# Channel-major x and output, scans of two states, and 1 MB adding DMAs in a selective-scan and sign-weight FFN layer

### What does this kernel compute?

```python
# L0_attn_x: (16, 2048, 2048) fp32; R = 128, N = 16; FFN hidden 8192
def attn(x):                                  # x is the normalized input
    xz = einsum('btd,rd->btr', x, W_xproj)    # -> delta_r (128), B (16), C (16)
    delta = softplus(einsum('btr,dr->btd', delta_r, W_dt) + b_dt)
    dA = exp(delta[..., None] * -exp(A_log))  # 16 states for each channel
    Bu = delta[..., None] * B[:, :, None, :] * x[..., None]
    # over t:  h = dA_t * h + Bu_t ;  y_t = sum over states of h * C_t
    return y + x * D_param
def ffn(x):
    hidden = relu(einsum('bsd,hd->bsh', x, sign(up_weight)) * up_scale)
    return einsum('bsh,dh->bsd', hidden, sign(down_weight)) * down_scale * output_scale
xn = layernorm(x)
out = x + attn(xn) + ffn(xn)
```

### Which lines change?

x is also handed in as `xt`, channel-major, and the output is written channel-major, so that the fp32 transposes, `ps_z`, `dx` and `f` go away. `x + D * xn` is one VectorE operation, `acc` is added to it by two GpSimd additions, and the FFN result is added from PSUM by one VectorE operation. Bu, the scan and the product each treat two states, 1024 columns, in one instruction. The scan starts at zero: the first dA column of each state is set to zero, and in tiles with a carried state the first Bu column is written by ScalarE as `u*B + dA*state`. The products of states 4 to 15 are gathered in groups of four states (1 MB) in two buffers, and from the second tile on each group is added into `acc` by one DMA, one after the other. Three banks take the FFN results where two did.

```diff
-LA = 4
-LB = 4
+LB = 3
+NFB = 3
 NWR = 4
 NLD = 3
...
-        w_t = sb("w_t", [128, 3 * 2 * TT], F32)
-        acc = sb("acc", [128, 2 * 4 * TT], F32)
-        Bu = sb("Bu", [128, LB * TT], F32)
+        w_t = sb("w_t", [128, 2 * 2048], F32)
+        acc = sb("acc", [128, 2 * 2048], F32)
+        Bu = sb("Bu", [128, LB * 1024], F32)
...
-        ps_h = pst("ps_h", [128, LA * 512], F32)
-        ps_f = pst("ps_f", [128, 2 * 512], F32)
+        ps_h = pst("ps_h", [128, 2 * 1024], F32)
+        ps_f = pst("ps_f", [128, NFB * 512], F32)
         ps_m = pst("ps_m", [128, 512], F32)
-        ps_z = pst("ps_z", [128, 512], F32)
...
-            m_free = z_free = (s_ev0, 16)
+            m_free = (s_ev0, 16)
             for h in range(H_LO, H_HI):
-                s, o = divmod(h + 28, 32)
...
-                s, o = divmod(h - 43, 32)
-                if o == 0 and 0 <= s < STEPS:
-                    if s < NDC:
...
-                for s in f_trans_at.get(h, ()):
-                    pe.wait_ge(s_f, s + 1)
-                    pe.wait_ge(*z_free)
...
+                        act.wait_ge(s_delta, s + 1)
+                        act.activation(dA0[:, (s % 2) * N:(s % 2 + 1) * N],
+                                       negA[:, c * N:(c + 1) * N], AF.Exp,
+                                       scale=dslot(s)[:, 0:1]).then_inc(s_dA0, 1)
 
...
-                s, o = divmod(h - 13, 32)
-                if o == 0 and 0 <= s < STEPS:
-                    act.wait_ge(s_xc[s % 2], 16 * (s // 2 + 1))
...
                 P, o = divmod(h + 5, 4)
-                if o == 0 and 0 <= P < NPOS // 2:
-                    s, n = divmod(2 * P, N)
-                    if n == 0:
-                        act.wait_ge(s_delta, s + 1)
+                if o == 0 and 0 <= P < NP + 2:
                     if P >= 2:
                         act.wait_ge(s_w, P - 1)
-                        if carries((P - 2) // 128):
-                            act.wait_ge(s_st, carry_no(2 * (P - 2) + 1))
+                    if P >= 2 and carries((P - 2) // 128):
+                        col = 2 * (P - 2) % (NDC * N)
+                        act.copy(st[:, col:col + 2],
+                                 by_state(pair_bank(P - 2))[:, :, TT - 1]).then_inc(s_st, 1)
+                        act.wait_ge(s_st, carry_no(P - 2))
+                if o == 0 and 0 <= P < NP:
+                    s, j = divmod(P, PPS)
+                    if j == 0:
+                        act.wait_ge(s_delta, s + 1)
                     for e in range(2):
-                        a = (2 * P + e) % LA
-                        col = (s % NDC) * N + n + e
-                        act.activation(ps_h[:, a * 512:(a + 1) * 512], dslot(s), AF.Exp,
+                        col = 2 * P % (NDC * N) + e
+                        act.activation(pair_bank(P)[:, e * TT + 1:(e + 1) * TT],
+                                       dslot(s)[:, 1:TT], AF.Exp,
                                        scale=negA[:, col:col + 1]).then_inc(s_dA, 1)
+                    act.copy(by_state(pair_bank(P))[:, :, 0], cv_sb[:, 3:5]).then_inc(s_dA, 1)
+                    if s // NDC % SEQ:
+                        k, c = divmod(s, NDC)
+                        if j == 0:
+                            act.wait_ge(s_u, s + 1)
+                            act.wait_ge(s_cp, carried_steps(s))
+                        if c == 0 and j in (0, 4):
+                            act.wait_ge(s_bct[j // 2], 16 * (k + 1))
+                        for e in range(2):
+                            n = 2 * j + e
+                            o = P % LB * 1024 + e * TT
+                            act.activation(Bu[:, o:o + 1], bct[:, n * TT:n * TT + 1], AF.Identity,
+                                           scale=uslot(s)[:, 0:1],
+                                           bias=dA0[:, (s % 2) * N + n:(s % 2) * N + n + 1]
+                                           ).then_inc(s_put, 1)
 
...
-                    elif is_last_down(m):
-                        s = f_step(m)
-                        c = s % NDC
...
-                g, o = divmod(h, 2)
-                if o == 0 and 0 <= g < NPOS:
-                    s, n = divmod(g, N)
+                P, o = divmod(h, 4)
+                if o == 0 and 0 <= P < NP:
+                    s, j = divmod(P, PPS)
                     k, c = divmod(s, NDC)
-                    dve.wait_ge(s_dA, g + 1)
-                    dve.wait_ge(s_Bu, g + 1)
-                    first = 0.0
+                    b = P % LB
+                    dve.wait_ge(s_dA, 3 * P + 3)
+                    dve.wait_ge(s_Bu, P + 1)
                     if k % SEQ:
-                        dve.wait_ge(s_st, carry_no(g - 256))
-                        first = st[:, c * N + n:c * N + n + 1]
-                    a, b = g % LA, g % LB
-                    bank = ps_h[:, a * 512:(a + 1) * 512]
-                    dve.tensor_tensor_scan(bank, bank, Bu[:, b * TT:(b + 1) * TT], first,
+                        dve.wait_ge(s_put, N * (carried_steps(s) - 1) + 2 * j + 2)
+                    bank = pair_bank(P)
+                    dve.tensor_tensor_scan(bank, bank, Bu[:, b * 1024:(b + 1) * 1024], 0.0,
                                            ALU.mult, ALU.add).then_inc(s_scan, 1)
-                    if n % 2:
-                        i = n // 2 % 3
-                        if n < 4:
...
+                    if j < 2:
+                        to = aslot(s)[:, j * 1024:(j + 1) * 1024]
+                        if j == 0 and s >= 2:
+                            dve.wait_ge(s_y, s - 1)
+                    else:
+                        i = j // 2 - 1
+                        to = gslot(s, i)[:, j % 2 * 1024:(j % 2 + 1) * 1024]
+                        if j % 2 == 0 and 3 * s + i >= 2:
+                            dve.wait_ge(*group_free(3 * s + i - 2))
+                    if c == 0 and j in (0, 1, 4):
+                        if k == 0:
+                            dve.wait_ge(s_bct[{0: 1, 1: 3, 4: 5}[j]], 16)
+                        elif j != 1:
+                            dve.wait_ge(s_bct[{0: 1, 4: 3}[j]], 16 * (k + 1))
+                    dve.wait_ge(s_scan, P + 1)
+                    dve.tensor_tensor(to, bank, bct[:, (16 + 2 * j) * TT:(18 + 2 * j) * TT],
+                                      ALU.mult).then_inc(s_w, 1)
+
+                s, o = divmod(h - 26, 32)
+                if o == 0 and 0 <= s < STEPS:
+                    c = s % NDC
+                    dve.wait_ge(s_xc[s % 2], 16 * (s // 2 + 1))
+                    dve.wait_ge(s_xt[s % 2], 16 * (s // 2 + 1))
+                    dve.scalar_tensor_tensor(tslot(s), xslot(s), dpar_sb[:, c:c + 1], tslot(s),
+                                             ALU.mult, ALU.add).then_inc(s_t, 1)
+
+                s, o = divmod(h - 33, 32)
                 if o == 0 and 0 <= s < NDC:
                     dve.wait_ge(s_w, 8 * s + 8)
-                    dve.wait_ge(*added(s, 11))
-                    dve.tensor_tensor(aslot(s), aslot(s), w_t[:, 0:4 * TT],
+                    dve.wait_ge(s_padd, 4 * s + 4)
+                    dve.tensor_tensor(aslot(s), aslot(s), gslot(s, 2), ALU.add).then_inc(s_acc0, 1)
+                    dve.wait_ge(s_acc0, 2 * s + 1)
+                    a = aslot(s)
+                    dve.tensor_tensor(a[:, 0:1024], a[:, 0:1024], a[:, 1024:2048],
                                       ALU.add).then_inc(s_acc0, 1)
 
-                s, o = divmod(h - 47, 32)
-                if o == 0 and 0 <= s < STEPS:
-                    dve.wait_ge(s_zT, s + 1)
-                    dve.wait_ge(s_xz, 16 * (s + 1))
-                    dve.tensor_tensor(xz[:, :], xz[:, :], ps_z[:, :],
-                                      ALU.add).then_inc(s_zadd, 1)
-
                 for s in o_add_at.get(h, ()):
-                    dve.wait_ge(s_fT, s + 1)
+                    c = s % NDC
+                    m = s // NDC * UPT + NJ + 4 * c + 3
+                    b = turn[m] % NFB
+                    dve.wait_ge(s_mm, m + 1)
                     dve.wait_ge(s_zf[s % 2], 16 * (s // 2 + 1))
-                    dve.tensor_tensor(zslot(s), zslot(s), ps_z[:, :],
-                                      ALU.add).then_inc(s_oadd, 1)
...
+                s, o = divmod(h + 17, 32)
                 if o == 0 and 0 <= s < STEPS:
                     pool.wait_ge(s_delta, s + 1)
                     pool.wait_ge(s_xc[s % 2], 16 * (s // 2 + 1))
-                    if s:
-                        pool.wait_ge(s_Bu, 16 * s)
-                    pool.tensor_tensor(u_t[:, :], dslot(s), xslot(s),
...
+                    if s >= 2:
+                        pool.wait_ge(s_Bu, PPS * (s - 1))
+                        if (s - 2) // NDC % SEQ:
+                            pool.wait_ge(s_put, N * carried_steps(s - 2))
+                    pool.tensor_tensor(uslot(s), dslot(s), xslot(s), ALU.mult).then_inc(s_u, 1)
+                    if s // NDC % SEQ:
+                        c = s % NDC
```

(186 more changed lines are left out.)

139 lines of the change are left out of this document (33 added, 106 removed).

### Where does the old version spend its time?

One profiled execution on the slowest core, in us unless ns is written; L12 is line 12 of the kernel. 1 busy time (PEld: TensorE's weight loads), 2 busy tenths in 40 slices (PEclk: granted clock), 3 DMA queues, 4 the chain that ended last, 5 costly groups with the idle time before them and its releaser, 6 DMA issues.

```text
span 4321.7 us, 76248 instructions; the slowest of 8 cores (4309.0 to 4321.7 us)
## 1 busy us (share of the span) xinstructions
PE 4006.9 (93%) x20224; PEld 1953.5 (45%) x20224; DVE 3885.9 (90%) x3369; ACT 2616.5 (61%) x4677; POOL 3798.4 (88%) x3054
## 2 busy tenths in 40 slices
PE   3878887699999999999999999999999999999999
PEld 2333433244544455444444445444454445544444
DVE  3898887699999999999999899899999999999997
ACT  4998876666547665566546665466654765445542
POOL 2888787699989998999989999889998999899997
PEclk8999998899999999999999999999999999999999
DMA  6999999877887778877798678877788777886776
GB/s 200 299 280 264 298 300 310 257 177 177 230 224 198 184 183 236 225 184 189 191 246 217 168 190 217 227 194 179 186 231 224 188 184 192 221 207 149 172 187 170
DMA packets 620396, 924.42 MB, mean 214 GB/s; under 512 B 109216, under 2 KB 371648, under 8 KB 615360
## 3 DMA queue, kind: packets, MB, share of 16 engines
q1 hardware_dynamic: 553872, 681.97, 51.4%
q0 software_dynamic: 64512, 234.91, 29.3%
q10 hardware_dynamic: 1584, 2.65, 0.2%
HBM read 566.78 MB, written 117.70 MB: 158 GB/s over the span
## 4 chain that ended last, share of the span: by engine, by line
PE 33%; DVE 19%; issue 16%; DMA 13%; POOL 10%; ACT 4%; SPq 3%; DVEq 1%; ACTq 0%; POOLq 0%
PE ps_f L443 30%; DVE ps_h L679 16%; POOL Bu L785 8%; DMA acc<-w_t 7%; ACT wr L584 2%; PE ps_z L413 2%; DVE w_t L700 1%; SPq L831 1%; POOL acc L808 1%; DMA ld<-w 1%; ACT ps_h L618 1%; DMA scr_w<-wr 1%; DMA xn<-w 1%; PE ps_m L394 1%; POOL acc L800 1%
## 5 line engine op out<-in xcount | busy, mean ns | idle before, releaser
L785 POOL TENSOR_TENSOR Bu<-u,bct 128x512 f32<-128x512 f32 x2048 | 2396.5, 1210 | 225.0 <-DVE ps_h L679 185.3
L679 DVE TENSOR_TENSOR_SCAN ps_h<-ps_h,st,Bu 128x512 f32<-128x512 f32 x1536 | 1903.3, 1276 | 101.1 <-POOL Bu L785 57.9
L443 PE MATMUL ps_f<-hid,wr 128*128 128x512 bf16 x8192 | 1857.1, 385 | 132.3 <-ACT wr L584 108.2
L443 PE MATMUL ps_f<-xn,wr 128*128 128x512 bf16 x8192 | 1847.8, 383 | 114.2 <-ACT wr L584 77.8
L618 ACT ACTIVATE ps_h<-delta,negA 128x512 f32<-128x512 f32 x2048 | 1331.4, 682 | 509.1 <-DVE w_t L700 313.9
L443 PEld LDWEIGHTS ps_f<-hid,wr 128*128 128x128 fp8e4 x8192 | 803.6, 99 | 1091.2 <-issue 206.1
L443 PEld LDWEIGHTS ps_f<-xn,wr 128*128 128x128 fp8e4 x8192 | 792.7, 98 | 1108.9 <-issue 225.4
L700 DVE TENSOR_TENSOR w_t<-ps_h,bct 128x1024 f32<-128x1024 f32 x768 | 940.6, 1225 | 94.0 <-DMA acc<-w_t 13.6
L802 POOL TENSOR_TENSOR acc<-acc,w_t 128x1024 f32<-128x1024 f32 x288 | 677.6, 2353 | 18.8 <-DMA acc<-w_t 13.6
L679 DVE TENSOR_TENSOR_SCAN ps_h<-ps_h,Bu 128x512 f32<-128x512 f32 x512 | 601.7, 1215 | 53.1 <-POOL Bu L785 34.7
L602 ACT COPY st<-ps_h 128x2 f32<-128x2 f32 x768 | 119.2, 155 | 805.4 <-DVE w_t L700 525.8
(11 more groups left out here) (66 smaller groups left out, 1355.0 us busy)
## 6 DMA issues: line engine op xcount, KB each, us to landing
acc<-w_t POOLq DMA_DIRECT2D x448, 512.0 KB, 6.6
wr<-scr_w SPq DMA_DIRECT2D x896, 256.0 KB, 4.1
ld<-w SPq DMA_DIRECT2D x129, 512.0 KB, 9.8
ld<-x SPq DMA_DIRECT2D x98, 512.0 KB, 4.5
hid<-w SPq DMA_DIRECT2D x64, 512.0 KB, 9.0
scr_w<-wr SPq DMA_DIRECT2D x128, 256.0 KB, 10.2
xz<-x SPq DMA_DIRECT2D x128, 256.0 KB, 6.6
scr_z<-xz SPq DMA_DIRECT2D x128, 256.0 KB, 5.8
```

The source lines that it names most:

```text
L443: ins = pe.matmul(ps_f[:, b * 512:(b + 1) * 512], wslot(m)[:, i * 128:(i + 1) * 128], rhs, start=(i == 0 and (j < NJ or q == 0)), stop=(i ...
L679: dve.tensor_tensor_scan(bank, bank, Bu[:, b * TT:(b + 1) * TT], first, ALU.mult, ALU.add).then_inc(s_scan, 1)
L785: pool.tensor_tensor(Bu[:, b * TT:(b + 1) * TT], u_t[:, :], bct[:, n * TT:(n + 1) * TT], ALU.mult).then_inc(s_Bu, 1)
```

### How fast was the old version?

| | us |
|---|---|
| timed runs, median (lowest to highest) | 4382.15 (4318.83 to 4491.38) |
| profiled execution, its own time | 4322.74 |
| its span, slowest core | 4321.7 |
| PE / VectorE / GpSimd / ScalarE busy | 4006.9 / 3885.9 / 3798.4 / 2616.5 |
| DMA of the software queue, of the hardware queue q1 (share of 16 engines) | 29.3% / 51.4% |

### What did the forecast say?

PE, VectorE and GpSimd were taken to be near their limit together. A step was to go from 32.1 to about 30.9 us, 1.2 us in each of 112 steps, 135 us off 4322: 4195 us, range 4070 to 4370.

### Faster or slower?

The kernel now needs 5.6% more time.

| | us |
|---|---|
| changed kernel, median of 10 runs (lowest to highest) | 4582.13 (4560.41 to 4761.7) |
| kernel before, median of 10 runs (lowest to highest) | 4353.7 (4318.83 to 4774.15) |
| ratio to before, with its 95% interval | 1.056 (1.0505 to 1.0614) |

The account below looks back on a forecast made before the run.

Parts of the forecast that it names:

- VectorE keeps its two 512-column additions (0.68 us): On VectorE, the two 512-column additions of a step stay, at 0.68 us for an operation of 512 columns.
- PE: the transposes went: PE loses 16 fp32 transposes a step, 2.1 us, which leaves about 29.5 us of its 31.6 busy.
- Scans: On VectorE, a pair of scans goes from 2.55 to about 2.3 us, which saves 2.0 us a step.
- GpSimd: the sum right: GpSimd loses two 2.35 us additions and one DMA issue, gains two additions of about 1.2 us: 3 us less a step.
- short first-column operations: ScalarE gets short operations for the first columns, inside its slack in most pairs; no size given.
- DMA waits: 1 MB lands in 9.5 to 11 us; VectorE's product opening the third group waits 1 us a step.
- The first tile: The first tile, bound by weight loading and conversions, gives little; no size given.
- The other side: 1 MB DMAs land in 13 us or more, VectorE waits 4 us, step 33.5, 4480 us; slower by over 2%: 0.14.

### Why was the prediction wrong?

**The main cause.** Two new costs on VectorE, which sets the pace, outweighed what the change saved: `x + D*xn`, with both tensors in SBUF, is held up while GpSimd works, and products wait for 1 MB adding DMAs. A step of 16 states went from 32.1 to 34.1 us: 1.3 us less for scans, 1.9 us more for the two 512-column additions, 2.2 us more of waiting for the adding DMAs, and 0.8 us less of other idle time. With the operation `x + D*xn` given a PSUM input the changed kernel went from 1.056 to 1.022 of the time before; with that and 512 KB adding DMAs in place of 1 MB it went to 0.986. These two kernels leave out `D*xn`, so they show what the operand's place costs and not a usable layer.

The forecast was a step of 30.9 us. Of the 3.2 us between it and the measured 34.1, 1.9 are the additions, 1.4 the DMA waits and 0.7 the scans, less 0.8 us of other idle time.

**The step that failed: "VectorE keeps its two 512-column additions (0.68 us)".** The forecast priced them as before. That is true of their number, not of their operands. Before, both read one tensor from PSUM. Of the new ones, `x + D*xn` reads both from SBUF, and it took 2452 ns on average. In all 59 cases between 1600 and 3600 us it ended 0.55 to 0.56 us after an operation of GpSimd did. With one input in PSUM it took 751 ns, also in the 42 of 61 cases that lay wholly under tensor operations of GpSimd. The Trainium skill, "SBUF — State Buffer", section "Who interferes with whom", states that a VectorE instruction with two SBUF inputs contends with a GpSimd instruction that reads SBUF; this case's traces agree (2452 ns against 751). The removal of the PE transposes had a price there: their result in PSUM had been one input of the addition that this operation replaced. It is not the whole miss: with this cost gone the kernel was still 2.2% slower than before, and the DMA waits, further down, stood at 2.1 us a step.

**PE: the transposes went, the time only in part.** PE was forecast to lose 2.1 us a step and to be busy 29.5. Its busy time fell from 492 to 446 us in 500, which by the step is from 31.6 to 30.4. The FFN's matmuls took about 388 ns each instead of 381, at a granted clock of 0.96 instead of 0.99. VectorE's waits for the transposes, 28.8 us in 2000, are gone, 0.5 us a step.

**Scans: right in kind, too large in size.** Forecast were 2.0 us a step, from a mean duration of 1.276 us. Consecutive instructions overlap in the trace, so the busy time is the better source: 918.0 + 301.7 us for 997 scans are 1.22 us each, 19.6 a step. A two-state scan took 2.29 us, as forecast, 18.3 us a step. The saving is 1.3 us. The forecast's own sum is loose here too: 2.0 us off 32.1 leave 30.1, and with 1 us of waiting 31.1, not 30.9.

**GpSimd: the sum right.** 3 us less a step were forecast. With its DMA issues its groups took 30.8 us a step before and 27.9 after. Two errors met in this: the two short additions took 1.45 and 1.69 us where about 1.2 was forecast, and the Bu operations of two states took 1 us less a step than those of one. VectorE's waits for Bu, 45.7 us in 2000, are gone, 0.7 us a step. GpSimd was idle 491 us in 2000 waiting for VectorE's scans. But an engine with slack was still in the way: what it did run held up `x + D*xn`.

**ScalarE** was forecast to take its short first-column operations inside its slack in most pairs. In most it did: VectorE waited for it before 17 of 469 scans, 22.1 us in 2000 or 0.4 us a step.

**DMA waits: the mechanism right, the size missed.** One us a step was forecast, with 9.5 to 11 us for 1 MB to land. It landed in 9.2 (median), and yet the wait was 2.4 us. The forecast looked at one place, the product that opens the third group and needs the first group's buffer. The trace has two. The second is the product that opens the second group of the next step, which needs the buffer of the third group. The changed kernel's view of `acc`, 1600 to 3600 us (who waited for it; landing min/median/max):

```profile
  DVE w_t L671: 139.4, 75
...
DMA to landing us min/median/max: 7.2/9.2/13.5
```

Of these waits about 90 us (44 times) stood at the first place, 1.5 us a step, and 49 us (31 times) at the second, 0.8 us a step. At the second the DMA itself starts late: GpSimd issued it 7.9 us (median) after its last product had ended, and the first group's 0.9 us after. VectorE's and GpSimd's timelines of one such case:

```profile
3011.83 1.23 DVE L671 TENSOR_TENSOR w_t<-ps_h,bct 128x1024 f32<-128x1024 f32 x1
...
3030.70 1.23 DVE L671 TENSOR_TENSOR w_t<-ps_h,bct 128x1024 f32<-128x1024 f32 x1 [0.87 <-DMA acc<-w_t]
```

```profile
3018.94 2.13 POOL L775 TENSOR_TENSOR Bu<-u,bct 128x1022 f32<-128x1022 f32 x1 [1.41 <-DVE ps_h L654]
3021.01 0.87 POOL L805 DMA_DIRECT2D acc<-w_t  x1
```

The product that completed the third group began at 3011.83 and took 1.2 us. GpSimd issued the DMA only at 3021.01, behind a Bu that had waited for VectorE, and at 3030.70 the product had waited 0.87 us for it. So GpSimd's program order costs time as well as the size of the transfer. With 512 KB DMAs that release half a buffer and are issued behind each pair, no product waited for one. How much of that is the size and how much the earlier issue was not separated.

**The first tile** was forecast to give little. It was slower: 256 positions of Bu were done by 650 us before, and after the change the same work (128 pairs) by about 676 us. VectorE's views up to 650 us, before and after:

```profile
L708 DVE TENSOR_TENSOR acc<-acc,w_t 128x2048 f32<-128x2048 f32 x15 | 39.7, 2644 | 2.6 <-DVE w_t L700 2.6
```

```profile
L686 DVE TENSOR_TENSOR acc<-acc,w_t 128x2048 f32<-128x2048 f32 x14 | 45.1, 3221 | 0.0
...
L689 DVE TENSOR_TENSOR acc<-acc 128x1024 f32<-128x1024 f32 x14 | 31.0, 2218 | 1.5
L679 DVE SCALAR_TENSOR_TENSOR xq<-xc,dpar_sb,xq 128x512 f32<-128x512 bf16 x15 | 24.5, 1631 | 0.0
```

There the operations with both inputs in SBUF are longer too: the 2048-column addition went from 2644 to 3221 ns, an addition of 1024 columns came new with 2218 ns, and `x + D*xn` took 1631.

**The other side had been named with half of the mechanism.** The forecast put a slower ending down to 1 MB DMAs that land in 13 us or more and make VectorE wait 4 us a step. They landed in 9.2 us at the median and 13.5 at most, and the wait was 2.4 us; the rest came from an operation that the forecast held unchanged. The price given was too low as well: 4 us of waiting in place of 1 make the 30.9 us 33.9, not 33.5.

### What carries over to other kernels?

When an operation of VectorE changes beside a busy GpSimd, look at where its inputs lie and not only at its size: one that had a PSUM input and gets two SBUF inputs can wait for GpSimd, here 1.7 us on average for `x + D*xn`, which takes 0.75. Before two costs are treated one at a time, ask whether removing one makes the other larger: 512 KB adding DMAs alone made this kernel slower (from 1.056 to 1.079), and with the blocked operation out of the way they made it faster (from 1.022 to 0.986). For a double-buffered chain of transfers, write down for each buffer when it is full, when the issuing engine's program comes to the transfer, and when it lands.

### What did the runs show of the hardware?

- A VectorE operation of 512 columns with both tensors in SBUF lasted 743 to 9733 ns in the stretches read here, the two shortest, 743 and 744 ns, with no operation of GpSimd beside them. With one input in PSUM it lasted 750 to 753. It can be held over more than one GpSimd operation: in one case it lasted 4.62 us, over two tensor operations of GpSimd and a DMA issue that followed one another without a gap, and ended 0.56 us after the last.
- Adding DMAs from SBUF to SBUF: 512 KB landed in 6.5 to 7.1 us, 1 MB in 9.2 us. The Trainium skill, "DMA: Bandwidth & Descriptors", section "Anatomy of one DMA — SWDGE (gpsimd) path", fits the time of one DMA as about 2.0 us plus its bytes over 436 GB/s. An estimate by it, which counts the bytes once, is 3.2 us for 512 KB and 4.4 us for 1 MB. The measured times, with the DMA engines 80% to 97% busy, are about twice that, and the measurement decides.
- A ScalarE write of a single column into Bu (an activation with scale and bias read from tensors) took 378 ns, 2.7 times the 142 ns of its copy of two columns.
